# Causal attention in groups of four heads: another order of steps, and row maxima two heads at a time

### What is the reference?

```python
def proj(w, bias):
    y = x @ w + bias
    return y.reshape(b, t, H, HD).transpose(0, 2, 1, 3)
q, k, v = proj(wq, bq), proj(wk, bk), proj(wv, bv)
scores = jnp.einsum('bhqd,bhkd->bhqk', q, k) * scale
mask = jnp.triu(jnp.full((t, t), NEG, jnp.float32), k=1)
attn = jax.nn.softmax(scores + mask, axis=-1)
out = jnp.einsum('bhqk,bhkd->bhqd', attn, v)
out = out.transpose(0, 2, 1, 3).reshape(b, t, d)
return out @ wo + bo
```

### What was edited?

A list of the 40 steps replaces the nested loops, and the exp part runs 22 steps behind the maxima, across the groups' borders, rather than a whole group behind. A step on TensorE is now: one pair of maxima products (two heads, contraction rows 0 to 47 and 64 to 111, three products of pieces rather than six, into two banks), two score products, the value product of the step before, the second pair of maxima, and the other two score products. VectorE takes the maximum of two heads with one instruction over twice the elements. Scores have three single banks, and ScalarE takes exp of one head at a time, twice as many instructions. GpSimd splits the maxima into pieces, in place of VectorE. The loads of Q and K are more and smaller, and the first group's K goes through ScalarE's queue. The core of the diff, removed lines mostly left out:

```diff
+    STEPS = [(c, n) for c in range(NC)[::-1] for n in range(CT * (c + 1))]
+    NS = len(STEPS)
+    LAG = 22
+    MAIN, REST = 3 * DA, 3 * DA
+    ENDS = {c: max(j for j, s in enumerate(STEPS) if s[0] == c) for c in range(NC)}
+    MAX_TURN = {(ENDS[c] + 2) % NS: c for c in range(NC)}
+    OUT_TURN = {(ENDS[c] + LAG + 2) % NS: c for c in range(NC)}
+    HEADS = NS * GH
+    MR = 3 * 2 * CT
+    N2 = 2 * B
...
-        Pr = r.sb("Pr", [P, 4, 2, CH])
+        Pr = r.sb("Pr", [P, 2, GH, CH])
...
-        ST = r.ps("ST", [P, 2, 2, CH])
-        MX = r.ps("MX", [P, 3, CH])
+        ST = r.ps("ST", [P, 3, CH])
+        MX = r.ps("MX", [P, 2, 2, CH])
...
+        MAIN_OF = (0, 1, 0), (1, 0, 0)
+        REST_OF = ((0, 1, 2), (2, 1, 0)), ((1, 0, 1, 2), (2, 2, 1, 0))
+        ones_in = r.sem("ones_in")
+        LOADS = 16 * 2 * (2 * len(MAIN_OF[0]) + len(REST_OF[0][0]) + len(REST_OF[1][0]))
+        def st_bank(x):
+            return 1 if x == HEADS - 1 else x % 3
+        def exps_before(x, first):
+            if first and x < 3:
+                return 0
+            return {HEADS - 1: 2, 0: 0, 1: 2}.get(x, 0 if x % GH == 2 else 1)
+        def load(eng, i, a, c, which=(0, 1)):
+            for m in which:
+                for half in range(2):
+                    for at, pieces in ((64 * half, MAIN_OF[m]), (0 if half else MAIN + 3, REST_OF[half][m])):
+                        for n, x in enumerate(pieces):
+                            src = qk[m, x, bass.ds(i, 1), 64 * a + 32 * half:64 * a + 32 * half + 32, c * CH:(c + 1) * CH]
+                            eng.dma_start((Q, K)[m][at + DA * n:at + DA * n + DA, a, c, 2 * half:2 * half + 2],
+                                          src.rearrange("a (h d) t -> d (a h) t", d=DA)).then_inc(in_q[a][c], 16)
...
+            def maxima(c, n, p):
+                rr, w = n % CT, c - n // CT
+                cols = (rr + 1) * P if w == c else CH
+                if p == 0 and rr == 0 and c == NC - 1:
+                    pe.wait_ge(in_q[mxg[1]][w], LOADS)
+                    pe.sem_inc(in_q[mxg[1]][w], -LOADS)
+                pe.wait_ge(mx_free, 1)
+                pe.sem_inc(mx_free, -1)
+                for half in range(2):
+                    k = slice(64 * half, 64 * half + MAIN)
+                    mm = pe.matmul(MX[:, (u[0] + p) % 2, half, 0:cols], Q[k, mxg[1], c, 2 * half + p, rr * P:(rr + 1) * P],
+                                   K[k, mxg[1], w, 2 * half + p, 0:cols], start=True, stop=(w < c))
+                if w < c:
+                    mm.then_inc(mx_done, 1)
+            def masked(c, n, p):
+                rr, w = n % CT, c - n // CT
+                if w == c:
+                    for half in range(2):
+                        mm = pe.matmul(MX[:, (u[0] + p) % 2, half, rr * P:(rr + 1) * P], identb[:], above[:],
+                                       start=False, stop=True)
+                    mm.then_inc(mx_done, 1)
...
+            def scores_t(eg, e, h):
+                c, n = STEPS[e]
+                x = GH * e + h
+                need = exps_before(x, first and eg is mxg)
+                if need:
+                    pe.wait_ge(p_ready, need)
+                    pe.sem_inc(p_ready, -need)
                 r0 = (n - CT * c) * P if n >= CT * c else 0
+                rows = MAIN + 3 + REST if h < 2 else 64 + MAIN + 3
+                bank = ST[:, st_bank(x)]
+                mm = pe.matmul(bank[:, r0:], K[0:rows, eg[1], n // CT, h, n % CT * P:(n % CT + 1) * P],
+                               Q[0:rows, eg[1], c, h, r0:], start=True, stop=(n < CT * c))
                 if n >= CT * c:
+                    mm = pe.matmul(bank[:, r0:r0 + P], identb[:], below[:], start=False, stop=True)
+                mm.then_inc(st_done, 1)
...
+            for j in range(NS if mxg is not None else LAG + 2):
+                eg, e = now_at(j, mxg, old) if j < LAG or mxg is not None else (None, None)
+                if mxg is not None:
+                    maxima(*STEPS[j], 0)
+                    masked(*STEPS[j], 0)
                 if eg is not None:
+                    if first and e == 0:
+                        pe.wait_ge(ones_in, 32)
+                    if e == 0:
+                        pe.wait_ge(vg_ready, 1)
+                        pe.sem_inc(vg_ready, -1)
+                    if STEPS[e][1] == 0:
+                        pe.wait_ge(m_in[STEPS[e][0]], 32)
+                        pe.sem_inc(m_in[STEPS[e][0]], -32)
+                    for h in range(2):
+                        scores_t(eg, e, h)
+                eg_b, e_b = before_at(j, mxg, old)
+                if eg_b is not None:
+                    if mxg is None and e_b == NS - 1:
+                        pe.wait_ge(p_ready, 2)
+                        pe.sem_inc(p_ready, -2)
+                    elif e:
+                        pe.wait_ge(p_ready, 1)
+                        pe.sem_inc(p_ready, -1)
+                    pv(eg_b, e_b)
+                if mxg is not None:
+                    maxima(*STEPS[j], 1)
+                    masked(*STEPS[j], 1)
+                if eg is not None:
+                    for h in range(2, GH):
+                        scores_t(eg, e, h)
+                if mxg is not None:
+                    u[0] += 2
+                t_max, t_out = turns_at(j, mxg, old)
+                if t_max is not None:
+                    turn_max()
+                if t_out is not None:
+                    if mxg is None and t_out == 0:
+                        pe.wait_ge(o_ready, 1)
+                        pe.sem_inc(o_ready, -1)
+                    turn_out()
...
+        def act_group(act, first=False):
+            for e, (c, n) in enumerate(STEPS):
+                r0 = (n - CT * c) * P if n >= CT * c else 0
+                for h in range(GH):
+                    act.wait_ge(st_done, 1)
+                    act.sem_inc(st_done, -1)
+                    act.activation(Pr[:, e % 2, h, r0:], ST[:, st_bank(GH * e + h), r0:], ACT.Exp).then_inc(p_ready, 1)
+                    if n == 0 and h == 2 and not (first and e == 0):
+                        act_out(act, (c + 1) % NC)
...
+                return dve.tensor_reduce(mx[:, c % 2, :, p, rr, w], MX[:, (u[0] - 1) % 2, :, 0:cols], AX.X, ALU.max)
...
+            def pieces():
+                pool.wait_ge(mneg_ready, 1)
+                pool.sem_inc(mneg_ready, -1)
+                ch.link(pool.tensor_copy(mp[:, :, 0], mneg[:]))
+                ch.link(pool.tensor_tensor(mrest[:], mneg[:], mp[:, :, 0], ALU.subtract))
+                ch.link(pool.tensor_copy(mp[:, :, 1], mrest[:]))
+                pool.tensor_tensor(mp[:, :, 2], mrest[:], mp[:, :, 1], ALU.subtract).then_inc(mp_ready, 1)
...
```

More of the change, by code:

```diff
@@ L970 @@
 GH = 4
[L971 to L973 removed]
+STORES = 16 * 3 * 2
 def phase_qkv(kit, S, early):
@@ L1037, in step @@
                     if now:
-                        act.wait_ge(stored[now[1]], 96)
-                        act.sem_inc(stored[now[1]], -96)
+                        act.wait_ge(stored[now[1]], STORES)
+                        act.sem_inc(stored[now[1]], -STORES)
                         split(now[1], 0)
@@ L1141, in phase_attention @@
         Vg = r.sb("Vg", [P, 2, TT, GH, 32])
-        Pr = r.sb("Pr", [P, 4, 2, CH])
+        Pr = r.sb("Pr", [P, 2, GH, CH])
         above = r.sb("above", [P, P], BF16)
         below = r.sb("below", [P, P], BF16)
[L1145 to L1149, removed]
+        mx = r.sb("mx", [P, 2, 2, 2, CT, NC])
+        mneg = r.sb("mneg", [P, 2, 2 * CT])
+        mrest = r.sb("mrest", [P, 2, 2 * CT])
+        mp = r.sb("mp", [P, 2, 3, 2 * CT], BF16)
+        mrow = r.sb("mrow", [2 * MR, NC, P], BF16)
+        ones = r.sb("ones", [4, 2 * CH], BF16)
         O = r.sb("O", [P, CH])
         rden = r.sb("rden", [P, 2, CT, GH])
-        ST = r.ps("ST", [P, 2, 2, CH])
-        MX = r.ps("MX", [P, 3, CH])
+        ST = r.ps("ST", [P, 3, CH])
+        MX = r.ps("MX", [P, 2, 2, CH])
         OV = r.ps("OV", [P, CH])
-        masks, in_q = r.sem("masks"), [[r.sem(f"in{a}{c}") for c in range(NC)] for a in range(2)]
+        masks, filled, in_q = r.sem("masks"), r.sem("filled"), [[r.sem(f"in{a}{c}") for c in range(NC)] for a in range(2)]
         m_in = [r.sem(f"m_in{c}") for c in range(NC)]
@@ L1158, in phase_attention @@
         mx_done, mx_free = r.sem("mx_done"), r.sem("mx_free")
-        mp_ready, mt_done, mrow_ready = r.sem("mp_ready"), r.sem("mt_done"), r.sem("mrow_ready")
+        mneg_ready, mp_steps, mp_ready = r.sem("mneg_ready"), r.sem("mp_steps"), r.sem("mp_ready")
+        mt_done, mrow_ready = r.sem("mt_done"), r.sem("mrow_ready")
         ov_done, o_ready, tr_done = r.sem("ov_done"), r.sem("o_ready"), r.sem("tr_done")
         vg_ready, vg_free, steps, consts = r.sem("vg_ready"), r.sem("vg_free"), r.sem("steps"), r.sem("consts")
-        chunks = list(range(NC))[::-1]
@@ L1183, in sp_group, with max_rows, renew @@
+        def max_rows(sp, a, c):
+            sp.wait_ge(mrow_ready, 1)
```

(213 more changed lines are left out.)

53 lines of the change are left out of this document (13 added, 40 removed).

### What does the profiler show before the change?

How to read it: one execution, slowest core, us unless ns; L and a number is a source line. 1 busy time by engine, 2 the same in 40 slices (tenths; PEclk the granted TensorE clock), 3 DMA queues, 4 the chain that set the end, 5 groups by cost and what they waited for, 6 DMA issues and landing times. The chain is left out here.

```text
span 3267.9 us, 42926 instructions
## 1 busy us (share of the span) xinstructions
PE 2563.5 (78%) x12543; PEld 1378.2 (42%) x12543; DVE 1938.9 (59%) x4351; ACT 1305.9 (40%) x2332; POOL 48.7 (1%) x69
## 2 busy tenths in 40 slices
PE   3188459995989758999999999995368787758796
PEld 1133236663557422334334333323235554445564
DVE  6859944444122448888878877824834469972323
ACT  2134323332331440566656656672135554412212
POOL 0000000000000002000000000000000000000000
PEclk7599779997999875899999999997689998969989
DMA  2100010000000132010111011001000000000000
GB/s 82 55 0 0 0 39 14 13 13 13 1 0 1 39 117 77 11 31 21 31 31 30 22 31 38 4 2 34 0 1 1 1 1 1 1 30 0 26 0 26
DMA packets 70599, 68.16 MB, mean 21 GB/s; under 512 B 12689, under 2 KB 68241, under 8 KB 70417
## 3 DMA queue, kind: packets, MB, share of 16 engines
q1 hardware_dynamic: 70416, 65.93, 6.8%
HBM read 48.72 MB, written 16.78 MB: 20 GB/s over the span
## 5 line engine op out<-in xcount | busy, mean ns | idle before, releaser
L1332 DVE TENSOR_REDUCE att_mx<-att_MX 128x1 f32<-128x512 f32 (+3 forms) x1280 | 706.8, 605 | 140.1 <-DVEq L1330 134.2
L1315 ACT ACTIVATE att_Pr<-att_ST 128x1024 f32<-128x1024 f32 (+3 forms) x640 | 550.8, 894 | 334.3 <-ACTq L1314 331.9
L1227 PE MATMUL att_MX<-att_K,att_Q 96*128 96x512 bf16 (+3 forms) x1280 | 469.5, 370 | 53.8 <-PEq L1224 49.9
L1196 PE MATMUL att_ST<-att_Q,att_K 99*128 99x512 bf16 (+3 forms) x1280 | 435.3, 353 | 16.1 <-PEq L1268 14.5
L1210 PE MATMUL att_OV<-att_Pr,att_Vg 128*32 128x512 f32 (+3 forms) x2560 | 301.1, 542 | 0.1
L1196 PEld LDWEIGHTS att_ST<-att_Q,att_K 99*128 99x128 bf16 x1280 | 122.4, 98 | 283.7 <-issue 232.7
L1227 PEld LDWEIGHTS att_MX<-att_K,att_Q 96*128 96x128 bf16 x1280 | 126.6, 99 | 226.2 <-issue 177.9
L712 PE MATMUL cmx_pF<-cmx_xm,cmw_Wfk 128*128 128x512 f32 x256 | 129.3, 653 | 22.5 <-PEq L710 22.5
L922 PE MATMUL ffn_pF<-ffn_fT,ffn_w1T 128*128 128x512 f32 x256 | 117.7, 616 | 17.3 <-PEq L920 17.3
L721 PE MATMUL cmx_pO<-cmw_Wfv,cmx_kf 128*128 128x256 f32 x512 | 114.6, 380 | 7.2 <-PEq L719 7.2
L1230 PE MATMUL att_MX<-att_above,identb 128*128 128x128 bf16 x512 | 119.5, 234 | 0.0
(11 more groups left out here) (331 smaller groups left out, 4049.9 us busy)
## 6 DMA issues: line engine op xcount, KB each, us to landing
qk_pieces<-qkv_piece SPq DMA_DIRECT2D x48, 256.0 KB, 2.8
att_Q<-qk_pieces SPq DMA_DIRECT2D x192, 64.0 KB, 2.2
att_K<-qk_pieces SPq DMA_DIRECT2D x192, 64.0 KB, 2.2
nrm_xin<-in_x SPq DMA_DIRECT2D x8, 512.0 KB, 3.8
cmx_xin<-in_x SPq DMA_DIRECT2D x8, 512.0 KB, 3.8
out<-x SPq DMA_DIRECT2D x8, 512.0 KB, 2.9
nrm_wmod<-in_L_wmod SPq DMA_DIRECT2D x2, 1536.0 KB, 10.0
ffw_w<-in_w SPq DMA_DIRECT2D x2, 1024.0 KB, 6.9
```

The source lines that it names most:

```text
L1196: mm = pe.matmul(ST[:, e % 2, hh, r0:], K[0:ROWS, eg[1], n // CT, h, n % CT * P:(n % CT + 1) * P], Q[0:ROWS, eg[1], c, h, r0:], start=True ...
L1227: mm = pe.matmul(bank[:, 0:cols], Q[0:KQ, mxg[1], c, h, rr * P:(rr + 1) * P], K[0:KQ, mxg[1], w, h, 0:cols], start=True, stop=not last)
L1315: act.activation(Pr[:, e % 4, :, r0:], ST[:, e % 2, :, r0:], ACT.Exp).then_inc(p_ready, 1)
L1332: return dve.tensor_reduce(mx[:, c % 2, h * CT + rr, w:w + 1], MX[:, (u[0] - 1) % 3, 0:cols], AX.X, ALU.max)
```

### How fast was the old version?

| what | value |
|---|---|
| time, median of 3 | 3270.8 us (3270.59 to 3276.05) |
| span of the profiled execution | 3267.9 us |
| PE, DVE, ACT busy, share of the span | 78%, 59%, 40% |
| attention's maxima matmuls | 1280, first start 1231.6 us, last 2139.8 us |
| attention's exps (ACT) | 640, 550.8 us busy, 894 ns mean |
| attention's max reductions (DVE) | 1280, 706.8 us busy, 605 ns mean |

### What did the forecast say?

TensorE set the old pace; a loop through ScalarE would hold new steps at 2.88 us on average. Combined 858, maxima alone 50 and exps alone 58 sum to 966 against 995 us, 29 less: 3240 us, range 3170 to 3292.

### What happened to the run time?

New time over old: 1.0185, so slower.

The changed kernel takes 3328.8 us (median of 4, 3325.2 to 3338.6) against 3270.8 us: a ratio of 1.0185, 95% interval 1.0165 to 1.0205, so 58 us slower.

A forecast was written before the change was run, and what follows sets the result against it.

The forecast's parts named there:

- The loop: Combined steps: value product waits for the previous step's fourth exp, behind it pair, third score, two exps; 2.89 us a full step.
- its forecast of 858 us: Stretch where maxima and exps run together: 298 combined steps after the change, 858 us against 818 before.
- Shorter exps give some back: Combined steps: shorter exps on the diagonal offset by output copies and masks, 2.88 us a step on average.
- output copies and masks: Combined steps: these take away what the shorter diagonal exps give back, leaving an average of 2.88 us.
- The saving by the shorter lag: Stretches of one part alone: maxima alone 50 us against 90, exps alone some 58 against 87.
- The rival in the prediction: TensorE pairs: two heads' products don't overlap, loop grows 0.22 us over 298 steps, about 3305 us; chance of slower 0.20.
- a step saves two products, about 0.45 us: TensorE: two heads' maxima run side by side in different array rows, saving two products, about 0.45 us a step.
- VectorE stays below: Combined steps: VectorE stays below the pace, a two-head reduction costing at most two of 684 ns, 2.74 us a step.

### Why was the prediction wrong?

The forecast was 29 us less, 3240 us (3170 to 3292); measured were 58 us more, 3328.8.

- **Main cause: the order of the new step is paced by a loop through ScalarE that is longer than the old step was.** The value product waits for the fourth exp of the step before, and the third score, on which ScalarE goes on, waits behind that product and a pair of maxima. A full step (512 queries, no mask, no transpose) takes 3.06 us, against 2.90 before. All 298 combined steps took 920 us; at the old mean of 2.92 they would have taken 871, so the longer step costs 49 us of the 58. With the third score moved ahead of the value product the full step took 2.88 us, with the second pair moved to the step's end 2.74.
- **The loop was in the prediction, and was mis-sized.** It had 1.00 + 0.22 + 0.38 + 1.19 + 0.1 = 2.89 us. The terms measured: the pair 0.32 where 0.22 was put, the third score 0.39 for 0.38, the two signals 0.12 and 0.14 where 0.1 was put for both, and the two exps 1.09 where 1.19 was put, since one begins before the other has ended: 0.17 us more in all, 50 us over 298 steps, of the 62 by which this stretch overran its forecast of 858 us. That is the failed step. The other 12 lie in the average: 2.88 was taken for a loop of 2.89, and 3.09 was measured for one of 3.06. The Trainium skill, "ScalarE: Activation LUTs", section "What ACT_TABLE_LOAD costs", gives 186 ns + 0.833 ns per element for an activation with immediate scale and bias and lets neighbours overlap by 93 ns, which by an estimate makes 0.61 us for one exp and 1.13 for two; the trace agrees with 0.60 and 1.09.
- **"Shorter exps give some back" to a mean of 2.88.** They did: the 94 short steps took 2.74 us, 0.36 less than a plain step, some 34 us. But 60 steps in which TensorE transposes maxima or output (turns) took 3.65, 0.55 more than a plain step, 33 us; the prediction had set output copies and masks against the short exps, but no transposes. The kernel before did both transposes in one step, 28 of those at 4.20 us; the sum over a plain step was 36 us, so the turns are no part of the slowdown. They are why mending the loop pays so little: with both moves of the loop and the rows sent first the plain steps fell to 2.81 us, the turns rose to 4.13, and the kernel took 3283.4 us.
- **The saving by the shorter lag was right, but for a stall that was put at nothing.** The prediction had 50 us for the 22 steps of maxima alone and 58 for the exps alone (its 2.4 us a step there comes from no row; the exps alone took 87 us for 40 steps before). Measured: 52 us and a stall of 22, and 60. TensorE waited for the first maxima rows because SyncE sent them behind 104 issues for the second group; with the rows sent earlier the stretch took 54 us and the middle stayed at 920. The forecast had followed the diff on TensorE and ScalarE, not the order in which SyncE sends. The sum: 53 us for 18 more steps at the old 2.92, less 38 for the first stretch without the stall, less 27 for the last, plus 22 for the stall, plus 49 for the longer step, is 59, against 58 measured.
- **The rival in the prediction (products that don't overlap, 3305 us) had the sign right, by a mechanism that did not occur.** The two products of a pair do run side by side: their busy time at full width fell from 359 to 184 us. What failed is "a step saves two products, about 0.45 us": a pair takes 0.32 us to the start of the next product, and 0.1 more stands ahead of it where a score precedes, so that the two pairs of a step, one behind the value product and one behind a score, cost 0.74 us against 0.88 for four products: 0.14 saved, not 0.45.
- **"VectorE stays below" held for full steps of the changed kernel** (two reductions of 1.22 us in 3.06). It does not say that VectorE is never waited for: PE's waits for a free slot rose from 13.6 to 38.1 us in the stretch, some 33 of them about the turns, and to 65.1 with the second pair last. Once both moves had taken the loop out of the way, the slots paced the step: with the two pairs side by side, 24 of 46 full steps waited 0.1 or 0.2 us for a reduction to end and took 2.72 or 2.83 us in place of 2.61. With the turns put between the two pairs, on top of the three mends, the time fell from 3283.4 to 3263.0 us, 0.19% under the kernel before beside it (3269.3). So changes in the order of issue alone, on TensorE, VectorE and SyncE, took back all of the loss.

That the short steps are 0.19 us dearer than before may be the lag's doing: with a lag of a whole group the short maxima and the short exps met in the same steps, and with 22 mostly not. The two moves in the loop took 0.12 and 0.08 us off them, so a part is the loop's. No run here changed the lag.

### What carries over to other kernels?

When instructions are reordered, draw the loop through every engine that a step passes, with the signals, and price it before the engines' sums: here no engine was full, and the loop alone set 3.06 us. Products stacked into different rows of the array save only what their bare weight loads leave: here 0.14 us a step. And when a loop is mended, look for the steps in which something else stands (a transpose that takes one of two slots, an issue behind a hundred others): they decide how much of the gain arrives.

### What did the runs show of the hardware?

Between full-height bf16 products a weight load adds no time: in the kernel before such products follow each other every 0.22 us, and the load of one runs under the one before, as this one does under a product that started at 1454.67:

```profile
1454.68 0.10 PEld L1227 LDWEIGHTS att_MX<-att_K,att_Q 96*128 96x128 bf16 x1
```

At a change between a pair of 48 rows and a product of 99 or 115 rows, the load stands bare: in a full step of the changed kernel it starts at 1458.04, 0.31 after the pair, and again at 1458.58, 0.31 after a score, and the next product starts 0.32 us after the one before it. Between two pairs that follow each other it is hidden again: in the kernel with both moves of the loop and the rows sent first, the second pair starts 0.23 us after the first where its slot is free (the four loads begin at 1897.75, with the first pair at 1897.76), and 0.15 us after the end of VectorE's reduction where it is not. A full step there takes 2.61 us where nothing waits: 1.00 for the value product, 0.32 for the fourth score, 0.23 and 0.31 for the two pairs, and 0.22, 0.22 and 0.31 for the three scores ahead of the next value product. The Trainium skill, "TensorE: Matmul & The Clock Gate", section "The mechanism", says that the engine pulls a weight load ahead of matmuls in flight where it goes to rows of the array that don't conflict with theirs, or to the background weight buffer. The loads hidden between full-height products, and between pairs, go to rows in use and so would need the second; why a change between 48 rows and 99 or 115 loses it is not shown by any run here.
